# Two-layer recurrent and attention kernel: layer 0's first projections by halves of the tokens, key and query stacks loaded two rows at a time, and new instruction orders

### What is the reference?

```python
xn = _layernorm(x)                                  # x: (4, 512, 128)
s = ssm(xn)                                         # 16 states, scan over tokens, then @ Wout.T
g = _silu(block(xn))                                # block: the lines below
#   h = ln(xn); q, k, v = h @ Wq + bq, h @ Wk + bk, h @ Wv + bv      (16 heads of 8)
#   a = softmax(causal(q k^T / sqrt(8))) v @ Wo + bo + xn
#   h2 = ln(a); top-2 of 8 experts; moe = sum_e w_e * (gelu(h2 @ w1_e + b1_e) @ w2_e + b2_e); moe + a
x = x + s * g
xn = _layernorm(x)
s = attention_with_offsets(xn)                      # lags 0..64, 96, 128, 192, with pos_bias; gate; @ Wout
g = _silu(top2_moe(xn))                             # 8 experts, 128 -> 512 -> 128
x = x + s * g
```

### Which lines change?

- Layer 0's front (moments and reciprocal roots, key and query projections, splitting into parts, writing the parts) is done by halves of the tokens: twice as many instructions of half the size. The writes of parts become 12 of 64 KB.
- `Q_PARTS` and `K_PARTS` are laid out so that rows i and i + 4 of each group of 8 partitions come by one transfer. Layer 0 has 12 stack transfers of 128 KB in the place of 24 of 64 KB; layer 1 has 12 in the place of 24 too.
- The stacks lie in SBUF half by half, so a row of a transfer is one contiguous run on both sides. Layer 0's scores of the second half read keys by an access pattern over both halves.
- In the lists, the `bias` steps of ACT, DVE and PE stand behind the first row maxima (`bias:2`, `bias:4`, `bias:5`), and the `bc` step stands later. All five lists are reordered to their ends: layer 1's scores start among layer 0's last expert steps. The ACT list has 21 table loads written in it where it had 17.

```diff
-Q_PARTS = ((0, 1, 3), (2, 4), (5,))
-K_PARTS = ((0, 2, 5), (1, 4), (3,))
+Q_PARTS = ((2, (0, 0)), (1, (0, 1)), (0, (1, 2)))
+K_PARTS = ((0, (0, 0)), (1, (1, 1)), (2, (0, 2)))
 ROWS = 8
-TOP_HIGH, TOP_LOW = 6, 7
+TOP_HIGH, TOP_LOW = ROWS // 2 - 1, ROWS - 1
...
-        x:0 x:1 front:1 rows bias:0 rest part:0,0,1,0 part:0,0,1,1 stk:0,1,1,0,0 stk:0,1,1,0,1 stk:0,0,1,0,0
-        stk:0,1,1,0,2 stk:0,0,1,0,1 stk:0,0,1,0,2 stk:0,1,1,1,0 part:0,0,1,2 stk:0,0,1,1,0 stk:0,1,1,1,1 bcw
-        stk:0,0,1,1,1 stk:0,0,1,2,0 stk:0,1,1,2,0 bcl:0 bcl:1 bcl:2 bcl:3 weights:0,0 weights:0,1 weights:0,2
-        weights:0,3 weights:0,4 weights:0,5 weights:0,6 weights:0,7 bias:6 bcl:4 bcl:5 bcl:6 bias:7,0 bcl:7 bias:7,1
-        bias:7,2 bias:7,3 bcl:8 bcl:9 bcl:10 bcl:11 bcl:12 bcl:13 bcl:14 bcl:15 weights:1,0 weights:1,1 weights:1,2
...
+        x:0 x:1 front:1 rows bias:0 rest part:0,0,1,0 part:0,0,1,1 stk:0,0,1,0 part:0,0,1,2 part:0,1,1,0 stk:0,0,1,1
+        part:0,1,1,1 stk:0,0,1,2 stk:0,1,1,0 stk:0,1,1,1 bcw part:0,1,1,2 stk:0,1,1,2 bcl:0 bcl:1 bcl:2 bcl:3
+        weights:0,0 weights:0,1 weights:0,2 weights:0,3 weights:0,4 weights:0,5 weights:0,6 weights:0,7 bcl:4 bcl:5
+        bias:6 bcl:6 bcl:7 bcl:8 bcl:9 bcl:10 bcl:11 bcl:12 bcl:13 bcl:14 bcl:15 bias:7,0 bias:7,1 bias:7,2 bias:7,3
...
-        bvec turnhh:0@4 turnhh:1@0 projv:0,0 kproj:0@0 qproj:0 turnx:0 bc@4 delta@2 projv:0,1 bias:5,0@4 bias:5,1@3
-        max:0,0@0 max:0,1@6 max:0,2@2 max:0,3@0 max:0,4@6 turn:0,0,0 max:0,5@2 max:0,6@0 turn:0,0,1 unit:0,0@6
...
+        bvec turnhh:0@4 turnhh:1@0 kproj:0@2 projv:0,0 qproj:0 kproj:1@0 projv:0,1 qproj:1 turnx:0 bc@4 delta@0
+        max:0,0@2 max:0,1@6 max:0,2@0 max:0,3@2 max:0,4@6 max:0,5@0 turn:0,0,0 max:0,6@2 max:0,7@6 turn:0,0,1
+        unit:0,0@0 max:0,8@2 turn:0,0,2 unit:0,1@0 unit:0,2@6 turn:0,0,3 unit:0,3@0 pv:0,0@4 unit:0,4@6 pv:0,1@0
+        out:0,0,0 unit:0,5@6 max:0,9@6 pv:0,2@4 max:0,10@0 unit:0,6@2 bias:5,0@4 max:0,11@2 max:0,12@6 bias:5,1@4
...
-        front:0 table:1 pads:0 pads:1 rates turnhh:0 turnhh:1 norm qk:0 turnx:0 part:0,0,0,0 kmid:0 qmid:0 bc
-        part:0,0,0,1 stk:0,0,0,0,0 stk:0,0,0,0,1 part:0,0,0,2 stk:0,0,0,0,2 stk:0,1,0,0,0 stk:0,0,0,1,0 bias:1
-        stk:0,1,0,0,1 stk:0,0,0,1,1 stk:0,0,0,2,0 bias:3 delta stk:0,1,0,2,0 stk:0,1,0,1,0 stk:0,1,0,0,2 stk:0,1,0,1,1
-        dA:0 dA:1 dA:2 dA:3 turn:0,0,0 turn:0,0,1 unit:0,0 unit:0,1 dA:4 turn:0,0,2 unit:0,2 unit:0,3 unit:0,4 dA:5
...
+        front:0 table:1 pads:0 pads:1 rates turnhh:0 norm turnhh:1 qk:0,0 kmid:0,0 qk:0,1 part:0,0,0,0 qmid:0,0
+        kmid:0,1 part:0,0,0,1 part:0,0,0,2 turnx:0 stk:0,0,0,0 qmid:0,1 part:0,1,0,0 stk:0,0,0,2 stk:0,0,0,1 delta
+        stk:0,1,0,0 part:0,1,0,1 part:0,1,0,2 bc dA:0 dA:1 dA:2 stk:0,1,0,2 stk:0,1,0,1 bias:1 dA:3 turn:0,0,0
+        turn:0,0,1 unit:0,0 turn:0,0,2 unit:0,1 unit:0,2 turn:0,0,3 bias:3 unit:0,3 osb:0,0,0 unit:0,4 dA:4 dA:5
+        unit:0,5 osb:0,0,1 dA:6 osb:0,0,2 unit:0,6 unit:0,7 turn:0,1,0 osb:0,0,3 unit:0,8 unit:0,9 unit:0,10 unit:0,11
...
-        zeros bvec norm:0,0 norm:0,1 norm:1 hh:0 hh:1 norm:2 rates projv:0,0 qhead:0 kres:0 qk:0 bias:12 q2:0
-        projv:0,1 bias:2 bias:4 dt bias:5,0 bias:5,1 max:0,0 max:0,1 max:0,2 max:0,3 max:0,4 stB:0 max:0,5 scan:0
-        stB:1 max:0,6 scan:1 stB:2 stC:0 max:0,7 max:0,8 stC:1 max:0,9 max:0,10 scan:2 out:0,0,0 stB:3 max:0,11
...
+        zeros bvec norm:0,0 norm:0,1 norm:1,0 norm:1,1 hh:0 rates hh:1 norm:2 projv:0,0 kres:0,0 qhead:0,0 qk:0,0
+        kres:0,1 projv:0,1 q2:0,0 qhead:0,1 qk:0,1 q2:0,1 bias:12 dt max:0,0 max:0,1 max:0,2 max:0,3 max:0,4 max:0,5
+        max:0,6 max:0,7 stB:0 bias:2 stB:1 scan:0 stB:2 scan:1 scan:2 max:0,8 bias:4 max:0,9 bias:5,0 max:0,10
+        out:0,0,0 max:0,11 out:0,0,1 max:0,12 max:0,13 max:0,14 stC:0 max:0,15 out:0,0,2 max:0,16 stB:3 stC:1
+        out:0,0,3 bias:5,1 max:0,17 max:0,18 max:0,19 max:0,20 stB:4 max:0,21 scan:3 stC:2 max:0,22 max:0,23
...
-        keys0, queries0 = (stack_words[:, b, :].bitcast(BF16).rearrange("p (t c) -> p t c", t=PAIRS) for b in range(2))
-        keys1 = stack_words[:, 0, :].bitcast(BF16).rearrange("p (t b c) -> p t b c", t=PAIRS, b=HALVES)
+        keys0 = stack_words[:, 0, :].bitcast(BF16).rearrange("p (b t c) -> p b t c", t=PAIRS, b=HALVES)
+        queries0 = stack_words[:, 1, :].bitcast(BF16).rearrange("p (b t c) -> p b t c", t=PAIRS, b=HALVES)
+        keys1 = stack_words[:, 0, :].bitcast(BF16).rearrange("p (b t c) -> p b t c", t=PAIRS, b=HALVES)
         queries1_words = stack_words[:, 1, 0:PAIRS * HALVES * P // 2]
-        queries1 = queries1_words.bitcast(BF16).rearrange("p (t c) -> p t c", t=PAIRS)
-        stack_k, stack_q = (keys0, keys1), (queries0, queries1)
+        queries1 = queries1_words.bitcast(BF16).rearrange("p (b t c) -> p b t c", t=PAIRS, b=HALVES)
...
         def part_out(engine, issue, l, a, qk, part):
 
             engine.wait_ge(((q_head, q_mid, q_last), (k_head, k_mid, k_last))[qk][part][l], a + 1)
             src = (qpart, kpart)[qk][part]
-            if l == 0:
-                issue(scr_parts0[qk, part].rearrange("h p c -> p h c"), src[:].rearrange("p (h c) -> p h c", h=HALVES))\
-                    .then_inc(part_written[qk][part], 16)
-                return
-            if a:
-                engine.wait_ge(part_written[qk][part], 32)
-            issue(part_scr(1, a, qk, part), src[:, (queries(1, a), half(a))[qk]]).then_inc(part_written[qk][part], 16)
-
-        def stack_in(engine, issue, l, a, qk, part, i):
+            if l or a:
+                engine.wait_ge(part_written[qk][part], 16 * (HALVES * l + a))
+            issue(part_scr(l, a, qk, part), src[:, half(a) if qk else queries(l, a)]).then_inc(part_written[qk][part], 16)
+
+        def stack_in(engine, issue, l, a, qk, i):
 
             if l == 0:
                 engine.wait_ge(*((zeroed, 1) if qk else (queries_zero, 1)))
@@ -538,14 +540,14 @@
                 engine.wait_ge(s2_ps[0], len(units[0]))
                 if not qk:
                     engine.wait_ge(queries_clear, 1)
-            engine.wait_ge(part_written[qk][part], 16 * (l * (a + 1) + 1))
-            row = (Q_PARTS, K_PARTS)[qk][part][i]
-            if l == 0:
-                dst = (queries0, keys0)[qk][:, :, half(a)]
-            else:
-                dst = keys1[:, :, 1 - a, :] if qk else queries1[:, :, tile(a)]
-            issue(dst[row:P:ROWS], part_scr(l, a, qk, part).rearrange("(r t) c -> r t c", t=PAIRS))\
-                .then_inc((stacked0, stacked1)[l][a], 16)
+            row, parts = (Q_PARTS, K_PARTS)[qk][i]
+            for part in sorted(set(parts)):
+                engine.wait_ge(part_written[qk][part], 16 * (HALVES * l + a + 1))
+            dst = keys1[:, 1 - a] if qk and l else (queries0, queries1, keys0)[l + 2 * qk][:, a]
+            first, second = (part_scr(l, a, qk, part).rearrange("(r t) c -> r (t c)", t=PAIRS) for part in parts)
+            both_parts = bass.AP(tensor=first.tensor, offset=first.offset,
+                                 ap=[first.ap[0], [second.offset - first.offset, 2], first.ap[1]])
+            issue(dst.rearrange("p t c -> p (t c)")[row:P:ROWS // 2], both_parts).then_inc((stacked0, stacked1)[l][a], 16)
...
-                def all_keys():
-                    pe.wait_ge(hT_ready, HALVES)
+                def first_keys(a):
+                    pe.wait_ge(hT_ready, a + 1)
                     pe.wait_ge(pads_ready[0], 3)
-                    bank_wait(pe, ("kproj", 0))
-                    nc.tensor.matmul(ps[:, bank_of[("kproj", 0)], :], wkp[:], hT[:], start=True, stop=True)\
+                    bank_wait(pe, ("kproj", a))
+                    nc.tensor.matmul(ps[:, bank_of[("kproj", a)], 0:HW], wkp[:], hT[:, half(a)], start=True, stop=True)\
                         .then_inc(qk_ps[0], 1)
 
-                def all_queries():
-                    nc.tensor.matmul(ps[:, bank_of[("kproj", 0)] + 1, :], wqp[:], hT[:], start=True, stop=True)\
+                def first_queries(a):
+                    nc.tensor.matmul(ps[:, bank_of[("kproj", a)] + 1, 0:HW], wqp[:], hT[:, half(a)], start=True, stop=True)\
                         .then_inc(qk_ps[0], 1)
...
-                                ins = nc.tensor.matmul(ps[:, bank + j, c:c + n], queries0[r, t, tile(i)],
-                                                       keys0[r, t, 0:n], start=False, stop=True,
+                                if a:
+                                    o, kT = ps[:, bank + j, :].rearrange("p (b k) -> p b k", b=HALVES), keys0[r, :, t, :]
+                                else:
+                                    o, kT = ps[:, bank + j, c:c + n], keys0[r, 0, t, 0:n]
+                                ins = nc.tensor.matmul(o, queries0[r, a, t, tile(i - HT * a)], kT, start=False, stop=True,
                                                        skip_group_check=True)
                     else:
...
-                def norm():
+                def norm(a):
 
```

(30 more changed lines are left out.)

224 lines of the change are left out of this document (103 added, 121 removed).

### What does the profiler show before the change?

The page is one execution under the profiler, slowest core; times in us unless marked ns, Lnnn a source line. Parts: engine busy times, 40 slices in busy tenths (PEclk is TensorE's granted clock), DMA queues, the critical chain, the costliest instruction groups (busy, mean ns, idle before and its releaser), DMA issues.

```text
span 204.2 us, 4526 instructions; the slowest of 8 cores (201.1 to 204.2 us)
## 1 busy us (share of the span) xinstructions
PE 177.0 (87%) x1548; PEld 132.9 (65%) x1548; DVE 153.4 (75%) x395; ACT 137.5 (67%) x250; POOL 63.3 (31%) x86
## 2 busy tenths in 40 slices
PE   1097039999889999999999999999999999999971
PEld 0053012444435467987888987999999898787851
DVE  4527189999989999832699999456848728999953
ACT  4055244585368998997889995612785999896930
POOL 8366800432007966224166534110302000000000
PEclk9999755999969999999999999999999999999996
DMA  5622759999940899996035241378732320000000
GB/s 113 189 69 77 190 147 239 313 260 279 266 161 3 124 166 329 230 352 245 5 104 196 112 142 64 105 148 194 234 84 67 80 67 0 0 5 0 3 16 13
DMA packets 21590, 27.53 MB, mean 135 GB/s; under 512 B 4864, under 2 KB 12936, under 8 KB 21568
## 3 DMA queue, kind: packets, MB, share of 16 engines
q1 hardware_dynamic: 18880, 25.92, 46.7%
q10 hardware_dynamic: 2688, 1.32, 2.5%
HBM read 25.62 MB, written 1.61 MB: 133 GB/s over the span
## 4 chain that ended last, share of the span: by engine, by line
PE 75%; DVE 11%; issue 3%; POOL 3%; ACT 3%; ACTq 2%; DMA 2%; DVEq 0%; POOLq 0%
PE ps L895 20%; PE ps L878 13%; PE ps L882 7%; PE ps L817 7%; PE ps L797 5%; PE ps L750 3%; PE ps L653 3%; DVE maxq L1425 3%; PE ps L785 2%; PE ps L647 2%; PE ps L757 2%; PE ps L740 2%; DMA front<-in_front 2%; ACTq L547 1%; PE ps L764 1%
## 5 line engine op out<-in xcount | busy, mean ns | idle before, releaser
L895 PE MATMUL ps<-w2s,mid 128*128 128x128 f32 x384 | 51.2, 278 | 0.1
L895 PEld LDWEIGHTS ps<-w2s,mid 128*128 128x128 f32 x384 | 47.2, 192 | 3.4 <-issue 2.0
L1251 POOL TENSOR_TENSOR ssm<-ssm 128x512 f32<-128x512 f32 x16 | 25.5, 1596 | 28.8 <-DVE ssm L1507 28.4
L878 PE MATMUL ps<-h2T,w1s 128*128 128x256 f32 x128 | 32.8, 387 | 0.0
L1079 ACT ACTIVATE mid<-ps,rest 128x256 f32<-128x256 f32 x64 | 26.3, 480 | 5.9 <-PE ps L895 3.0
L1425 DVE TENSOR_REDUCE maxq<-ps 128x2 f32<-128x256 f32 (+3 forms) x32 | 24.9, 818 | 1.5 <-PE ps L750 1.4
L1023 ACT ACTIVATE probs_all<-ps 128x768 f32<-128x768 f32 (+1 forms) x24 | 20.4, 880 | 6.5 <-PE ps L785 6.3
L878 PEld LDWEIGHTS ps<-h2T,w1s 128*128 128x128 f32 x128 | 21.7, 190 | 3.6 <-ACT mid L1079 0.5
L971 ACT ACT_TABLE_LOAD x17 | 21.8, 1283 | 1.6 <-PEq L1695 1.3
L1568 DVE SCALAR_TENSOR_TENSOR acc<-ps,wts,acc 128x128 f32<-128x128 f32 x46 | 14.5, 345 | 10.4 <-PE ps L895 8.8
L1501 DVE TENSOR_TENSOR_SCAN ssm<-ssm,bc_mem 128x512 f32<-128x512 f32 x16 | 19.8, 1248 | 0.1
(11 more groups left out here) (203 smaller groups left out, 258.9 us busy)
## 6 DMA issues: line engine op xcount, KB each, us to landing
bc_mem<-scr_bc SPq DMA_DIRECT2D x16, 512.0 KB, 9.4
w1s<-in_w SPq DMA_DIRECT2D x16, 256.0 KB, 7.6
w2s<-in_w SPq DMA_DIRECT2D x16, 256.0 KB, 8.5
bias_kT<-scr SPq DMA_DIRECT2D x4, 1024.0 KB, 16.7
stack_words<-scr_parts SPq DMA_DIRECT2D x24, 64.0 KB, 2.6
stack_words<-scr_parts ACTq DMA_DIRECT2D x12, 64.0 KB, 3.6
rest<-in_rest SPq DMA_DIRECT2D x1, 472.0 KB
scr_parts<-kpart SPq DMA_DIRECT2D x3, 128.0 KB, 2.0
```

The lines of the kernel that those rows point to most:

```text
L878: ins = nc.tensor.matmul(ps[:, bank, 0:HW], w1s[:, e, tile(n % FT)], h2T[:, half(a)], start=True, stop=True)
L895: ins = nc.tensor.matmul(ps[:, out_bank(l, a, e), tile(i)], mid[:, m + P * i:m + P * (i + 1)], w2s[:, e, ft, :], start=(ft == 0 and i == 0 ...
L1251: nc.gpsimd.tensor_tensor(y, y, h_buf[:, m % SB, :], ALU.add).then_inc(y_added, 1)
```

### How long did it take before?

| | before |
|---|---|
| median of 3 runs, us | 207.9 (206.23 to 229.16) |
| the profiled execution: its time / its span, us | 205.99 / 204.2 |
| spans of the eight cores, us | 201.1 to 204.2 |
| PE busy, us (share) | 177.0 (87%) |
| DVE busy | 153.4 (75%) |
| ACT busy | 137.5 (67%) |
| POOL busy | 63.3 (31%) |
| PE's share of the chain that ended last | 75% |

### What was expected?

The prediction took the front (projections, parts, stack transfers, first scores) to bound the kernel until about 31 us, then TensorE. It summed 207.9 - 4 (front) - 1 (tail) + 0.5 (table loads) to about 202.5 us, range 197.5 to 208.

### Faster or slower?

The kernel now needs 4.3% more time.

The changed kernel takes 216.66 us (median of 4 runs, 215.27 to 218.59), the kernel before beside it on the same chip 207.36 us. The ratio is 1.0427, with a 95% interval of 1.0307 to 1.0547: slower by 4.3%. Ratios leave out executions in which one half of the chip ran slower than the other or that lay over 1.5% above the fastest of their kernel, so they are not exactly the quotients of the medians. The profiled execution of the changed kernel took 216.39 us, with a span of 214.6 us on core 1; the spans of its cores are 209.0 to 214.6 us.

A forecast was written before the change was run, and what follows sets the result against it.

The forecast's parts named there:

- The stack transfers bound the front: Layer 0's front: first scores wait until 30.9 us for stacks; 12 of 24 issues fewer start them near 25 us, 6 us earlier.
- the four late transfers that the forecast pointed at: Front: last four stack transfers, issued by ScalarE between 27.7 and 30.2 us, 0.62 us each, said to hold the first scores.
- Of the 6 us, 4 reach the end: From first scores to kernel end: of 6 us gained in the front, about 4 us were to shorten the total.
- some 3.5 us of bias steps fall among the maxima and half of them is hidden: VectorE's row maxima: some 3.5 us of bias steps move there; half of this expected to be hidden.
- Hidden behind TensorE's later work: After the first scores: TensorE's later work was to hide half of the cost of the moved bias steps.
- The tail gives 1 us: Last 14 us, where TensorE is busy for 9.0 us: the new tail may gain 1 us.
- the table loads cost 0.5 us: ScalarE, nearly full in the expert stage: four more table loads, 5.1 us in all, counted as 0.5 us lost.
- The other side: ScalarE and DVE, loaded with table loads and bias steps, starve TensorE: 6 us given back, 4 lost, about 211 us; chance 0.08.

### Why was the prediction wrong?

**"The stack transfers bound the front, so 12 fewer issues start the scores 6 us earlier."** Half right. The first row maximum came at 27.45 us instead of 31.99 us, and the stacks did come about as much earlier as forecast: the last one that the first scores need landed at 30.7 us before (issued at 27.3 us, landed 3.4 us later) and at 25.2 us with the halves and the paired transfers alone. Only 6 issues fewer remained, since 6 writes of parts were added, and how much of the lead is due to them and how much to the halves was not parted; the four late transfers that the forecast pointed at carry the second half of the tokens. But the stacks were not what the first scores waited for. TensorE had waited 8.5 us for the steps that build layer 1's position bias, its bias matmuls ended at 30.98 us, and the first scores followed at once. The forecast had no term for this chain. With the halves and paired transfers alone, and the bias steps left in front, the first maximum came 0.6 us earlier (31.37 us), and the kernel took 205.87 us beside 206.19 us of the kernel before: no change. Only with the bias steps moved as well did it come at 26.07 us. Two chains ended within 0.3 us of each other, and shortening one of them gives next to nothing. That the move of the bias steps in the old code would also have given nothing follows from the landing at 30.7 us, but it was not run.

**"Of the 6 us, 4 reach the end; some 3.5 us of bias steps fall among the maxima and half of them is hidden."** This is the step that failed, and it decides the outcome. The main cause of the slower kernel is its instruction order, not its code, and the largest part of it that a run isolates is the move of the bias steps out of the front into the row maxima: with the new code and the old lists, this move alone took the kernel from 205.87 to 213.67 us (ratios to the kernel before of 0.9993 and 1.0362), which is 7.8 of the 10.8 us up to the changed kernel's 216.66 us. Two things happened there. First, the lead was not kept even until the next landing. VectorE's list has the scan's steps between the maxima, and their B and C rows come from loads that the move doesn't bring forward (issued at 29.27 us after it, 28.58 us without it), so VectorE stood for 4.56 us and took its first step on them at 35.47 us instead of 36.20 us. Second, the bias steps on VectorE are 5.0 us, where 3.5 us were counted (4.0 us of them lie in the window that was read, 25 to 31 us, and the rest behind it). In front they had cost nothing extra, since VectorE would have stood there anyway; among the maxima they are paid in full and more, since every list is in order: TensorE's idle time between 31 and 95 us rose from 3.2 to 10.7 us, and the first residual of attention from 63.28 to 70.42 us. With the bias steps behind the last maximum instead, the residual came at 63.95 us, though the kernel still took 215.01 us, because the finished bias rows then load late, ahead of layer 1's weights. So nothing of the 6 us reached the end, and nothing was hidden. "Hidden behind TensorE's later work" was the wrong picture: until the experts start, at 76 us, TensorE has no later work that could go ahead, because the experts' input comes out of these very maxima.

**The rest, 213.67 to 216.66 us.** The spans of the slowest cores differ by 3.3 us, and 2.5 us of that is there at the first step of the scan on its B and C rows (35.47 and 37.97 us). In the changed kernel these rows are copied out of PSUM later, and their loads are issued at 30.91 us instead of 29.27 us. Its trace also shows VectorE without a row maximum from 34.97 to 44.82 us, and TensorE waiting 4.2 us for GpSimd's masks. Two masks put earlier gave some 3 us, loosely measured, in a version with the early copy. What each of these is worth in the changed kernel was not isolated.

**The losses do not add.** With the bias steps alone put back in front, the changed kernel took 218.21 us, and not some 209 us. Against the new code with the old lists its span is 13.0 us longer: 7.6 us of that stand at the first step of the scan (43.80 against 36.20 us), where TensorE's bias matmuls had waited 9.7 us for a bank that the late copy of the B and C rows empties, and 4.7 us lie between this step and the first residual (31.8 against 27.1 us). So the rest of the new order loses by itself as well; which of its steps cost the 4.7 us stays open. Taking the 9.7 us wait away by an earlier copy gave 229.21 us, through the collision described below.

**"The tail gives 1 us, the table loads cost 0.5 us; the sum is about 202.5 us."** Mis-sized, and it hardly matters. The sum itself is wrong by 1 us: 207.9 - 4 - 1 + 0.5 is 203.4 us. From the first GELU to the end it is 128.1 us before and 129.1 us after, so all of that (layer 1's new order, the tail, 5.1 us more of table loads on ScalarE) comes to a loss of 1.0 us where a gain of 0.5 us was summed. The cores of the kernel before differ by as much (127.9 to 129.1 us).

**The other side, "ScalarE and VectorE, loaded in their fullest stretches, starve TensorE, for about 211 us", at 0.08.** Its size was nearer than the forecast's, and the bias steps on VectorE were one of its two loads; for the table loads nothing shows a cost (no more than the 1.0 us above). The chance was far too low: it was the case of an engine that is nearly full (13.90 of 15 us at 50 to 65 us) getting 5 us more, in lists where every step is in order.

### What carries over to other kernels?

When a step is brought forward, follow the lead through the in-order list to the next thing that must land; if that isn't brought forward too, the lead is spent standing there. Before moving work out of a wait, ask what the engine would do in the wait instead: work done in idle time is free, and the same work in the fullest list is paid, with the other lists' waits on top. And when two chains end at nearly the same moment, shortening one of them gives next to nothing: look for what else ends there before pricing the first.

### What did the runs show of the hardware?

**Small transfers behind large ones.** A 64 KB write of parts takes some 2 us to land in the changed kernel (median 2.2 us for the two from ScalarE's queue between 25 and 50 us). In the changed kernel with the copy of the B and C rows put earlier, the same write from ScalarE's queue was issued just before four 512 KB loads and the 256 KB weight loads behind them, which go by SyncE's queue. It took 7.66 us, while the 512 KB loads took 8.6 us. With the bias steps back in front as well, it was issued 3 us behind the first of these loads and took 9.04 us. On another core of the execution with 7.66 us, with the write issued 4.7 us ahead of the loads, ScalarE stood for 2.12 us in place of 6.45 us, and the core ended 14.3 us earlier (206.4 and 220.7 us; not all of it need come from this). That the write was slowed by loads started from another engine agrees with the Trainium skill, "DMA: Bandwidth & Descriptors", section "Issuing engines are not separate DMA queues": transfers started from different engines run on the same 16 DMA engines and interleave.

**A shared port.** The timeline of the changed kernel, where VectorE splits the two halves of the queries:

```profile
16.37 2.48 POOL L1276 TENSOR_TENSOR bias_kT<-bias_kT 68x1088 f32<-68x1088 f32 x1
...
17.24 1.89 DVE L1404 TENSOR_TENSOR qpart<-mid,qpart 128x256 bf16<-128x256 f32 x1
...
20.34 1.57 POOL L1248 TENSOR_SCALAR ssm<-xnT,front 128x512 f32<-128x512 f32 x1 [1.49 <-ACT xnT L949]
...
20.71 0.59 DVE L1404 TENSOR_TENSOR qpart<-mid,qpart 128x256 bf16<-128x256 f32 x1 [0.66 <-ACT qpart L1004]
```

The same instruction on 128x256, with both inputs in SBUF, took 1.89 us for the first half and 0.59 us for the second. The first began at 17.24 us, during GpSimd's 2.48 us `tensor_tensor` on the bias table (16.37 to 18.85 us), and ended 0.28 us behind it; ScalarE's next copy waited 2.18 us for it. The Trainium skill, "SBUF — State Buffer", section "SBUF: two separate sides", has it that a VectorE instruction with two SBUF inputs and a GpSimd instruction that reads SBUF share a port pair, and that the one that starts second is fully blocked. The first half agrees with that, with 1.89 us beside 0.59 us. The second half does not show it: it began at 20.71 us, during a GpSimd `tensor_scalar` of 1.57 us that reads SBUF as well, and was over after 0.59 us, long before that. It was not quite undisturbed either, as the same instruction took 0.43 us with the new code and the old lists. In the kernel before, the 512-wide form took 0.68 us, and GpSimd's `tensor_tensor` began 0.16 us after it. With the new code and the old lists the first half took 1.32 us, and that kernel was as fast as the one before, so this wait did not set its end.
